# Ternary weights taken out of the head of a four-batch attention kernel, with its first loads split over two queues

**Profile.** How to read it: one execution, slowest core, us unless ns; L and a number is a source line. 1 busy time by engine, 2 the same in 40 slices (tenths; PEclk the granted TensorE clock), 3 DMA queues, 4 the chain that set the end, 5 groups by cost and what they waited for, 6 DMA issues and landing times.

```text
span 797.5 us, 15852 instructions
## 1 busy us (share of the span) xinstructions
PE 609.8 (76%) x6101; PEld 408.8 (51%) x6108; DVE 576.3 (72%) x1341; ACT 427.8 (54%) x1070; POOL 196.3 (25%) x133
## 2 busy tenths in 40 slices
PE   2878777878887977798887899649789987777622
PEld 1556443556555552553644665336465675554511
DVE  4578797776876555755667787896667758899975
ACT  1243314654666564286677387465855772733722
POOL 2001330232332225144162142322431121111010
PEclk9898988999999998999999999959999997997875
DMA  7470002000100200020020010002002000000000
GB/s 201 107 175 2 2 1 46 2 2 17 32 2 2 47 2 0 2 47 2 1 48 1 10 38 2 1 1 48 2 2 60 2 1 1 2 1 14 2 13 14
DMA packets 27974, 18.96 MB, mean 24 GB/s; under 512 B 14878, under 2 KB 23676, under 8 KB 27900
## 3 DMA queue, kind: packets, MB, share of 16 engines
q1 hardware_dynamic: 27900, 17.95, 9.5%
HBM read 9.56 MB, written 1.05 MB: 13 GB/s over the span
## 4 chain that ended last, share of the span: by engine, by line
PE 47%; DVE 30%; ACT 11%; issue 9%; POOL 2%; DMA 0%; DVEq 0%; SPq 0%; POOLq 0%; ACTq 0%
PE ps L756 7%; PE ps L699 6%; PE ps L664 4%; PE ps L842 4%; ACT probs_l L953 3%; PE ps L791 3%; PE ps L687 3%; PE ps L849 3%; PE ps L779 3%; PE ps L819 2%; DVE rot_b L1239 2%; PE ps L798 2%; DVE rot_a L1251 2%; PE ps L809 2%; ACT squares L936 2%
## 5 line engine op out<-in xcount | busy, mean ns | idle before, releaser
L593 POOL TENSOR_TENSOR probs_l<-probs_l,row_sum_l 128x1024 f32<-128x1024 f32 x32 | 61.6, 1923 | 196.8 <-DVE row_sum_l L1267 196.8
L586 POOL TENSOR_TENSOR rot_a<-rot_a,rot_b 128x1024 f32<-128x1024 f32 x32 | 75.3, 2356 | 98.1 <-DVE rot_b L1239 98.1
L953 ACT ACTIVATE probs_l<-ps,neg_max_l 128x128 f32<-128x128 f32 x256 | 90.7, 381 | 9.4 <-DVE neg_max_l L1259 9.2
L756 PE MATMUL ps<-wqkv,hT_l 128*128 128x512 f32 x128 | 73.7, 659 | 18.2 <-DVE rot_b L1239 14.9
L1238 DVE TENSOR_TENSOR rot_a<-ps,rot 128x512 f32<-128x512 f32 x64 | 44.0, 688 | 56.2 <-ACT squares L936 49.9
L936 ACT ACTIVATE squares<-ps 128x512 f32<-128x512 f32 x64 | 38.7, 605 | 77.7 <-PE ps L756 73.4
L900 ACT ACTIVATE probsT<-ps 128x512 f32<-128x512 f32 (+1 forms) x96 | 47.9, 527 | 55.6 <-PE ps L687 54.8
L664 PE MATMUL ps<-k_diag,hT 32*128 32x308 f32 x256 | 60.0, 511 | 10.5 <-DVE probs L1119 3.2
L687 PE MATMUL ps<-ident,probs 128*128 128x128 f32 x320 | 52.6, 297 | 11.6 <-ACT probs L889 6.0
L842 PE MATMUL ps<-hT_f,w 128*128 128x512 f32 x96 | 53.7, 642 | 8.5 <-ACT gelu_g L985 3.9
L953 ACT ACTIVATION_READ_ACCUMULATOR probs_l<-ps,neg_max_l 128x1 f32 x256 | 56.4, 220 | 0.0
(11 more groups left out here) (165 smaller groups left out, 1361.9 us busy)
## 6 DMA issues: line engine op xcount, KB each, us to landing
v_win<-v_win SPq DMA_DIRECT2D x56, 128.0 KB, 2.3
score_bias<-fside_1x16xSxS SPq DMA_DIRECT2D x4, 616.0 KB, 8.1
wqkv<-L_ffn_wqkv SPq DMA_DIRECT2D x2, 768.0 KB
x_res<-x SPq DMA_DIRECT2D x4, 256.0 KB
out<-x_res SPq DMA_DIRECT2D x4, 256.0 KB, 2.3
w<-L_ffn_w SPq DMA_DIRECT2D x6, 128.0 KB
rot_a<-L_ffn_w SPq DMA_DIRECT2D x2, 256.0 KB, 3.0
probs_l<-c_rot SPq DMA_DIRECT2D x1, 512.0 KB
```

The costliest lines, as they stand in the source:

```text
L586: g.tensor_tensor(rot_a[:, t], rot_a[:, t], rot_b[:, t % 2], ALU.add).then_inc(rot_added.sem, 1)
L593: g.tensor_tensor(w, w, row_sum_l[:, t].unsqueeze(2).to_broadcast([P, LH, P]), ALU.mult).then_inc(probs_ready.sem, 1)
L756: mm(to, hl[:, tile(t)], wqkv[:, l, k * INNER:(k + 1) * INNER], start=True, stop=True).then_inc(ps.fill(it, "QK", t, k), 1)
L953: last = a(probs_l[:, t % 2, tile(hd)], ps.bank(it, "S", t, half)[:, tile(c)], ACT.Exp, bias=neg_max_l[:, t, hd:hd + 1], accum_out=row_sum ...
```

**Old kernel.**

| what | value |
|---|---|
| median of 3 runs | 799.3 us (792.95, 799.3, 799.3) |
| the profiled execution's own time | 799.39 us |
| its span, first to last instruction | 797.5 us |
| granted TensorE clock, mean | 0.915 |
| PE busy | 609.8 us (76%) |
| PEld busy | 408.8 us (51%) |
| DVE busy | 576.3 us (72%) |
| ACT busy | 427.8 us (54%) |
| POOL busy | 196.3 us (25%) |

**Task.**

```python
x = x + cross_attention(layernorm(x), ctx, ctx, Wq, bq, Wk, bk, Wv, bv, Wo, bo)       # 16 heads of 8, 77 keys
x = x + local_transformer(layernorm(x), wqkv, q_scale, k_scale, wo, ln_g, ..., w2, b2)   # 2 layers, windows of 64
x = x + cross_attention(layernorm(x), ctx, ctx, bias, w_out)                           # no projections
x = x + bitlinear(gelu(bitlinear(x, w1, b1)), w2, b2)
def weight_quant(w):
    scale = 1.0 / clip(mean(abs(w)), 1e-05)
    return clip(round(w * scale), -1.0, 1.0) / scale
```

**Change tried.** The ternary work leaves the head. DVE's part becomes `weight_units`, five units ahead of the first item of Z; PE's part becomes three units there ("bo", "wsum", "wturn"), which use the ring of stream F, bank 7, through the ordinary counters. In `ORDER`, DVE's list now begins "X3 Z2 X1 V3 X3 Z2 X2 V1 X2 Z1" and PE's "X3 Z1 X1 V1 X1 V1 X1 V1 X2 Z1 V1 X2 V6 Z1": the reductions and the sum for bo stand behind h of the first item, the scaling and rounding behind the scores of its second tile. The rest of the four lists is rewritten as well.

The first loads get five semaphores instead of one (`ident_in`, `k_in`, `q_in`, `v_in`, `o_in`), with waits at their first uses. ACT asks for the three loads of K and the two of Q; SP asks for x and context of batch 0 first, then ident, two loads of V, three for the output, then the second identity and the two ternary sources (`wd_loads`), then the 48 others as before. New waits stand where something of this would be overwritten or is first used: the rotary tables on DVE wait for `wint_ready` (the projections overwrite `rot_a`), ACT's first copy of a local output waits for "wsum" (the ones lie in `oT_l`), PE's first masked scores for `wd_in` (the second identity), and the bitlinear of the items C for "wturn". POOL begins its list on `pads_zeroed` instead of `first_in`, and waits for "bo" before it adds `bo_row`.

```diff
+    weights = [(CROSS[0], (name,), 1) for name in ("bo", "wsum", "wturn")]
-    layers = {..., "F": feed_ring("F")}
+    layers = {..., "F": weights + feed_ring("F")}
...
     "tensor":
-        "X4 V1 X2 V1 X3 V4 X1 V2 X1 V2 X1 V4 X1 V1 X1 V1 X1 V2 X3 V1 X1 V4 X1 V1 X1 V2 P1 V1 X1 V3 P1 V1 X2 V2 P1 V2 "
+        "X3 Z1 X1 V1 X1 V1 X1 V1 X2 Z1 V1 X2 V6 Z1 X1 V1 X1 V2 X2 V4 X1 V2 X3 V4 X1 V1 X1 V2 X1 V2 X1 V1 P1 V1 P1 V1 "
...
     "vector":
-        "X6 V1 X1 V2 X2 V1 X3 V1 X2 V1 X2 V1 X1 V2 Z1 V2 X1 Z1 P1 X2 V1 P1 X3 V1 P1 X2 P2 V1 P2 V1 P1 V1 X1 P1 X1 P1 "
+        "X3 Z2 X1 V3 X3 Z2 X2 V1 X2 Z1 X1 V1 X2 V2 X1 V1 X1 V1 Z1 V2 X2 Z1 X1 P1 V1 X1 P1 X1 P1 X1 V1 X3 P2 V1 P2 V1 "
...
+        k_loads = [(wk, io["L0_xattn_Wk"]), (bias_cols[:, 1:2], column(io["L0_xattn_bk"])), (head_mask, io["c_head"])]
+        q_loads = [(wq, io["L0_xattn_Wq"]), (bias_cols[:, 0:1], column(io["L0_xattn_bq"]))]
+        v_loads = [(wv, io["L0_xattn_Wv"]), (flat_ones, io["c_flat"])]
+        o_loads = [(bias_cols[:, 2:3], column(io["L0_xattn_bv"])), (bo_row, row(io["L0_xattn_bo"])), (wo, io["L0_xattn_Wo"])]
+        wd_loads = [(ident_b, io["c_ident_b"]), (wq_raw[:, 0]..., io["L1_ffn_w1"]...), (wq_raw[:, 1], io["L1_ffn_w2"])]
...
-                for dst, src in ident_loads: ...
-                sp.dma_start(wq_raw[:, 0]...)
-                sp.dma_start(wq_raw[:, 1], io["L1_ffn_w2"]).then_inc(wd_in, 16)
                 load_x(0)
-                for dst, src in first_loads: ...
+                sp.dma_start(ident, io["c_ident"]).then_inc(ident_in, 16)
+                for dst, src in v_loads: ...
+                for dst, src in o_loads: ...
+                for dst, src in wd_loads: ...
                 sp.wait_ge(pads_zeroed, 2)
                 for dst, src in loads: ...
...
+                for dst, src in k_loads:                       # ACT, ahead of its list
+                    act.dma_start(dst, src).then_inc(k_in, 16)
+                for dst, src in q_loads:
+                    act.dma_start(dst, src).then_inc(q_in, 16)
...
+            def weight_units(it):                              # DVE
+                dve.wait_ge(wd_in, 16 * len(wd_loads))
+                for k in range(2):
+                    last = v.tensor_reduce(w_step[:, k, 0:1], wq_raw[:, k], AX, ALU.add, apply_absolute_value=True)
+                last.then_inc(wsum_ready, 1)
+                yield
+                dve.wait_ge(*ps.full(it, "bo"))
+                v.tensor_tensor(bo_row, bo_row, ps.bank(it, "bo")[:, 0:D], ALU.add).then_inc(ps.empty(it, "bo"), 1)
+                yield
+                dve.wait_ge(*ps.full(it, "wsum"))
+                step(v.tensor_scalar(w_step[:, :, 1], ps.bank(it, "wsum")[:, 0:2], 1.0 / (F * D), 1e-5, ALU.mult, ALU.max))
+                v.reciprocal(w_step[:, :, 2], w_step[:, :, 1]).then_inc(ps.empty(it, "wsum"), 1)
+                dve.wait_ge(*ps.drained(it, "wsum"))
+                for k in range(2):
+                    ... the three instructions as before, wint_ready behind the last
+                    yield
+                dve.wait_ge(*ps.full(it, "wturn"))
+                ... the two copies as before
+                yield
```

More of the change, by code:

```diff
@@ L161, in take @@
         return (banks[n % len(banks)], *group)
-    layers = {"P": feed_ring("P"), "T": attention_groups(), "S": in_turn(score_groups, STREAMS["T"]), "F": feed_ring("F")}
+    weights = [(CROSS[0], (name,), 1) for name in ("bo", "wsum", "wturn")]
+    layers = {"P": feed_ring("P"), "T": attention_groups(), "S": in_turn(score_groups, STREAMS["T"]), "F": weights + feed_ring("F")}
     for group in cross_groups():
@@ L407, in build @@
         ps = Banks(bank_order(), psum, [sem(f"filled{n}") for n in range(8)], [sem(f"emptied{n}") for n in range(8)])
[L410 removed]
+        ident_in, k_in, q_in, v_in, o_in = (sem(n) for n in ("ident_in", "k_in", "q_in", "v_in", "o_in"))
+        weights_in, bias_in, wd_in = (sem(n) for n in ("weights_in", "bias_in", "wd_in"))
         x_loaded = [sem(f"x{b}_loaded") for b in batches]
[L412 to L414 removed]
+        wsum_ready, wint_ready, pads_zeroed = sem("wsum_ready"), sem("wint_ready"), sem("pads_zeroed")
         stored, dve_step = sem("stored"), sem("dve_step")
@@ L515, in _ @@
             with nc.allow_non_contiguous_dma(reason="bias columns"):
-                for dst, src in ident_loads:
-                    sp.dma_start(dst, src).then_inc(idents_in, 16)
-                sp.dma_start(wq_raw[:, 0].rearrange("p (c d) -> p c d", c=FC),
-                             io["L1_ffn_w1"].rearrange("(c p) d -> p c d", p=P)).then_inc(wd_in, 16)
-                sp.dma_start(wq_raw[:, 1], io["L1_ffn_w2"]).then_inc(wd_in, 16)
-                load_x(0)
-                for dst, src in first_loads:
-                    sp.dma_start(dst, src).then_inc(first_in, 16)
+                load_x(0)
+                sp.dma_start(ident, io["c_ident"]).then_inc(ident_in, 16)
+                for dst, src in v_loads:
+                    sp.dma_start(dst, src).then_inc(v_in, 16)
+                for dst, src in o_loads:
+                    sp.dma_start(dst, src).then_inc(o_in, 16)
+                for dst, src in wd_loads:
+                    sp.dma_start(dst, src).then_inc(wd_in, 16)
                 sp.wait_ge(pads_zeroed, 2)
@@ L615, in _ @@
             mm, tr = nc.tensor.matmul, nc.tensor.transpose
-            pe.wait_ge(idents_in, 16 * len(ident_loads))
-            pe.wait_ge(pads_zeroed, 1)
-            pe.wait_ge(wsum_ready, 1)
-            mm(psum[0][:, 0:2], ones, w_step[:, :, 0], start=True, stop=True).then_inc(wsum_full, 1)
-            pe.wait_ge(wint_ready, 1)
-            turned_w = psum[1].bitcast(BF16)
-            for k in range(2):
-                for c in range(FC):
-                    last = tr(turned_w[:, (k * FC + c) * P:(k * FC + c + 1) * P], wq_int[:, k, tile(c)], ident_b)
-            last.then_inc(wintT_full, 1)
-            pe.wait_ge(first_in, 16 * len(first_loads))
-            mm(psum[2][:, 0:D], bias_cols[:, 2:3].to_broadcast([P, P]), wo, start=True, stop=True).then_inc(bo_full, 1)
-            pe.wait_ge(ternary_ready, 1)
+            pe.wait_ge(ident_in, 16)
             def opens(*key):
@@ L711, in feed_units @@
             def feed_units(it):
+                if it.index == 0:
+                    pe.wait_ge(o_in, 16 * len(o_loads))
+                    to = opens(it, "bo")
+                    mm(to[:, 0:D], bias_cols[:, 2:3].to_broadcast([P, P]), wo, start=True, stop=True).then_inc(ps.fill(it, "bo"), 1)
+                    yield
+                    pe.wait_ge(pads_zeroed, 1)
+                    pe.wait_ge(wsum_ready, 1)
+                    to = opens(it, "wsum")
+                    mm(to[:, 0:2], ones, w_step[:, :, 0], start=True, stop=True).then_inc(ps.fill(it, "wsum"), 1)
+                    yield
+                    pe.wait_ge(wd_in, 16 * len(wd_loads))
+                    pe.wait_ge(wint_ready, 1)
+                    to = opens(it, "wturn").bitcast(BF16)
+                    for k in range(2):
+                        for c in range(FC):
+                            last = tr(to[:, (k * FC + c) * P:(k * FC + c + 1) * P], wq_int[:, k, tile(c)], ident_b)
+                    last.then_inc(ps.fill(it, "wturn"), 1)
+                    yield
                 if it.stage == "C":
+                    pe.wait_ge(*ps.drained(CROSS[0], "wturn"))
                     pe.wait_ge(*intx_ready(it))
@@ L858, in _ @@
             a = nc.scalar.activation
-            act.wait_ge(first_in, 16 * len(first_loads))
+            with nc.allow_non_contiguous_dma(reason="bias columns"):
+                for dst, src in k_loads:
+                    act.dma_start(dst, src).then_inc(k_in, 16)
+                for dst, src in q_loads:
+                    act.dma_start(dst, src).then_inc(q_in, 16)
             def cross_units(it):
@@ L905, in feed_units @@
                 if it.stage == "C":
+                    act.wait_ge(*ps.full(CROSS[0], "wturn"))
                     act.wait_ge(*ps.full(it, "zT"))
@@ L962, in output_units @@
                     yield
+                act.wait_ge(*ps.full(CROSS[0], "wsum"))
                 for t in tiles:
@@ L1051, in integer_step @@
                 step(v.tensor_scalar(q_step[:, which], s[:, 0], w_step[:, which, 1:2], None, ALU.mult))
-            dve.wait_ge(wd_in, 32)
-            for k in range(2):
-                last = v.tensor_reduce(w_step[:, k, 0:1], wq_raw[:, k], AX, ALU.add, apply_absolute_value=True)
-            last.then_inc(wsum_ready, 1)
-            dve.wait_ge(wsum_full, 1)
-            step(v.tensor_scalar(w_step[:, :, 1], psum[0][:, 0:2], 1.0 / (F * D), 1e-5, ALU.mult, ALU.max))
-            step(v.reciprocal(w_step[:, :, 2], w_step[:, :, 1]))
@@ L1060, in _ @@
-            for k in range(2):
-                step(v.tensor_scalar(wq_tmp[:, k], wq_raw[:, k], w_step[:, k, 2:3], 1.0, ALU.mult, ALU.min))
```

(29 more changed lines are left out.)

24 lines of the change are left out of this document (15 added, 9 removed), and 73 rows, old and new, of the table ORDER.

**After the run.** Change in run time: -0.51%.

The changed kernel takes 793.75 us (median of 12 runs, 790.43 to 799.84) against 799.34 for the kernel before (12 runs, 792.95 to 801.43). The ratio is 0.9949 with a 95% interval of 0.9927 to 0.9972. The forecast was 794.4. Measured again, beside the kernels of the experiments, the same kernel gave 0.9897 (0.9864 to 0.9930); the two intervals hardly touch, so the size of the gain is known only as 0.3 to 1.4%.

A forecast was written before the change was run, and what follows sets the result against it. PE and DVE alternate in a hand-ordered relay, neither full. The first item gains 8.5 - 1.8 = 6.7 us, cut to 5.0 by the second x's arrival, the rest 0: 799.4 - 5.0 = 794.4 us, range 785 to 803.

The forecast's parts named there:

- The head: Start of the kernel: with the ternary weights moved out, DVE starts the first item at 4.0 us, 8.5 us earlier.
- the 3.7 to 4.5 given as a sign: First item: DVE's statistics of the first x starting at 3.7 to 4.5 us would show the forecast right.
- The small matmul for bo: First item: PE's matmul behind the transposes of h, near 9 us, fits in its 0.69 us wait for ACT.
- The ternary work: Beside the first item: reductions hidden in DVE's wait for scores, the rest costing 1.8 us, between 0 and 5.8.
- the 3.7 us behind the second tile: First item, behind the second tile's scores: DVE's scaling, clipping, rounding and copying, counted whole; may vanish or cost 3.7 us.
- The gate: Second item's start: its x lands at 39.0 to 40.9 us, so it gains 3.7 to 5.6 us, not 6.7.
- the transfers to be no limit: Second item's x: SyncE's issuing limits it, not transfers; five fewer issues bring it 2.4 us earlier.
- What comes back after it: Second item: the new order puts its K ahead of two output units, returning some 1.3 us, at most 1.87.
- The rest at zero: All four rewritten in-order lists, mostly moved by one to three positions: their sum taken as 0.
- The rival's 8.2 us wait: Faster rival, 254.5 to 262 us: DVE's wait for PE can go; 792.7 down to 784.5, middle 788.6, chance 0.30.
- The slower rival: First FFN: its second matmul, moved ahead, makes PE stand waiting for ACT's gelu; 802.6 us, chance 0.10.

The follow-up runs named there:

- the order of before: The changed kernel's head and loads, with the previous kernel's order for everything else and the ternary units inserted; 791.37 us, ratio to before 0.9895.
- the kernel with the busy wait: The changed kernel plus four never-read matmuls of constants on TensorE while it waits for the second context; 790.34 us, ratio to before 0.9901.
- the kernel with the early x: The changed kernel with the second batch's x and context asked for ahead of the 48 later weights; 791.85 us, ratio to before 0.9917.
- the head of before: The changed kernel's order, but ternary work first, old load order and single queue; ratio to before 0.9953 from seven of twelve runs, median of all twelve 800.88 us.

**Why the prediction was right.**

**The head.** Forecast 8.5 us sooner, measured 7.94. x and context were there at 4.61 and not 4.0, 3.4 us behind the context's issue, and just outside the 3.7 to 4.5 given as a sign. The reason for 4.0, that nothing is ahead of them on the queue, left out the other queue: with ACT's five loads moved to SyncE they were there at 3.95, and the engines' share from 2.5 to 5.4 was 0.60 instead of 0.88. ACT's table load ran at 3.12, before its input, and not behind the context's transpose; so h came 2.8 us behind the statistics instead of the 3.6 taken from the earlier trace rows, which made up for it: h is 8.8 us sooner. The small matmul for bo left PE 0.26 us of the 0.69 us wait, as forecast.

**The ternary work.** The sources landed at 10.17 and not 9.2, and DVE waited 1.66 us for them, still inside its wait for the first scores. For the 3.7 us behind the second tile the forecast took 1.8 of 0 to 5.8. From the first scores until it was ready for the second item, DVE took 22.6 us (13.96 to 36.56) and before 20.85 (23.77 to 44.62): 1.75 more, about what was taken. But this can't be called the price of the scaling and rounding, since leaving it out gave nothing. PE at half clock from 18.9 to 29.1 is the likelier cause, but no run isolates it. In the order of before the same stretch took 25.4 us, 4.6 more, so the term depends on where the units stand. DVE was ready 8.1 us sooner where 6.7 was forecast, because the first scores came 9.8 us sooner and not 8.5: 0.9 us from the table load, and the rest on PE, where one group of V's products ahead of the scores took 1.05 us instead of 1.91. It didn't matter, because of the next step.

**The gate.** Forecast: x there at 39.0 to 40.9, start 3.7 to 5.6 sooner. Measured: 40.80 and 3.8, at the late edge (40.09 when measured again). Issue was at 35.09, only 1.5 us sooner and not 2.4: shift_m came 2.26 sooner, but some small loads took longer to issue. The prediction held the transfers to be no limit. That is so in part: the engines' share was 0.07 to 0.33 in each us from 36 to 39, but 1.05 and 1.19 in the two after it, with 311 and 320 GB/s, and some 680 KB moved between 36 and the landing, where the pair has 294.5. So the end of the landing was shared with the pairs asked for behind. What the prediction quotes from the Trainium skill on issuing engines fits both findings: the second queue saved 2.3 us of issuing at shift_m, and its transfers did meet those of SyncE on the engines, as the 0.66 us at the first x suggest.

**What comes back after it.** K's spreading was at 43.55, 5.6 us sooner, as the moved unit promised; but the new order puts Q's product behind two groups of outputs, and the clock was halved, so the scores gained only 0.7 (54.03 to 53.33). The clock's part is shown: in the kernel with the busy wait they came at 51.38. The gain at Z0 was 4.75, for a forecast of 5.0; at the end 5.6 by the medians, 4.1 by the ratio, 8.0 by the medians of the second measurement.

**The rest at zero.** Right in sum, 0.9897 and 0.9895 with either order, but by luck and not by the reason given, that units move by only one to three positions. Against before, the changed kernel is 2.2 us behind at Z3 and 9.0 ahead at Z7. Against the kernel with the order of before it is 4.1 us behind at X3, 8.6 behind at Z3 and 1.9 ahead at X4. So the rewritten order costs 8.6 us up to Z3 and gives 10.6 back behind it, and that the gain of 4.75 us at Z0 is also about the gain at the end holds only because these two nearly cancel. Part of what comes back can be named. DVE's waits for ACT's squares, 270 to 440, in the kernel with the order of before and in the changed one (us in total, times, longest):

```profile
DVE rot_a L1272 <- ACT squares L956: 32.1, 18, 4.4
```

```profile
DVE rot_a L1273 <- ACT squares L957: 22.1, 16, 2.7
```

The rival's 8.2 us wait of "gated" did become 3.0 us at most. DVE's waits, 200 to 320, changed kernel:

```profile
DVE gated L1322 <- PE ps L856: 5.9, 3, 3.0
DVE inv_sum L1186 <- PE ps L692: 4.4, 1, 4.4
```

and a wait of 4.4 us for outputs is there in its place. That the removal gave nothing fits the nearly full PE of the earlier trace rows; the kernel with the order of before, which still has the wait of 8.2 us, ends the same. The slower rival, PE standing at the moved unit, didn't show: PE's longest wait at that line is 2.7 us.

**What to carry to other kernels.**

When a head is shortened, look first for the next input whose arrival is fixed by a list of transfers: it cuts the gain to what the list allows, and computation that fits into the wait for it costs nothing. In the order of before, where that wait didn't exist, the same computation held the item up. A shift at the start did reach the end of this relay in its old order, but compare a constant mark over the whole span, because the same lead can be lost where the clock falls. Small work with a distant deadline belongs in a wait that the trace shows, rather than in the busiest item.

**What the runs showed of the hardware.**

The long wait of PE was paid for again behind it. In the changed kernel PE stood for 5.69 us, and the granted clock was 0.50 from 39.4 to 46.2; with four matmuls of constants in that wait the clock was 1.00 and Z0 came 1.96 us sooner. The Trainium skill (TensorE: Matmul & The Clock Gate, section "HAM oscillation — how this bites in real kernels") says that an engine left waiting for a transfer is throttled again and starts its next tile cold; the trace agrees, with 0.50 behind the wait and 1.00 where it was filled. It isn't the only case, since the clock also fell in the kernel with the early x, which has no such wait (0.82 from 36 to 42).

The second finding is that leads of 2 to 4 us were lost without any change in the order or in the work, in stretches where the clock stood at 0.83 instead of 0.91 or 1.00. Whether a stretch is slowed changed from kernel to kernel of the same order, and even from one execution to another of the same kernel (0.91 and 1.00 from 160 to 180). Why it falls there in one and not in the other stays open, and so does the spread of one kernel's own runs, 792 to 804 for the one with the head of before.

The third is that a list of 48 loads isn't asked for in a fixed time. From shift_m to the second batch's x, SyncE took 29.0 us in the changed kernel and 28.1 in the same kernel measured again, and with it moved the start of the second item (40.80 and 40.09).
